# Attention heads on 32 rows each: row tiles in the first layer, all 128 rows in the second, and a later packing of contexts

### What is the reference?

```python
xn = layernorm(x)
# windowed attention, 16 heads of 8
scores = einsum('bqhd,bqwhd->bhqw', Q * scale, Kw)      # |key - query| <= 16
ctx    = einsum('bhqw,bqwhd->bqhd', softmax(where(valid, scores, -1e30)), Vw)
local_out = ctx @ out_w_loc.T + out_b_loc
# experts
hidden = gelu(einsum('bld,efd->blef', xn, w1) + b1)
fused  = sum_top4(gate * (einsum('blef,edf->bled', hidden, w2) + b2))
x = x + attention(xn) + fused
xn = layernorm(x)
x = x + causal_attention(xn) + ternary_ffn(xn)
```

### What does the change do?

Each head gets 32 rows of its own: 8 rows each for the low part and the two others, two rows for the shift (ones on the key side), the rest zero. In the first layer a product of one head then runs on one quarter of the array's rows, and its four neighbours write four banks; in the second layer k1_st keeps its copies for the four key heads and the products run over 128 rows. q_st and k_st shrink and the copies that masked heads go; the shift is added to all rows of q_st instead of being copied to eight. The masks of the natural scores follow the products. Weighing, shift and packing share one bank, and the packing of a tile comes just before the weighing of the next tile.

```diff
-ROWS = SPLIT + SHIFT
+SHIFT_AT = 3 * HD
...
-        k_st = sb("k_st", [P, H, KS], F32R)
+        k_st = sb("k_st", [P, G, KS], F32R)
...
+        PV_BANK = SHIFT_BANK = MISC
+        SHIFT_AT_COL, CTX_AT_COL = 2 * QT, 4 * QT
...
-            pool.wait_ge(cf32_arrived, 16)
-            pool.wait_ge(w1_ready, 1)
-            g.tensor_copy(*own_rows(3)).then_inc(rows_pool, 1)
...
             def context(tile):
-                act.wait_ge(e_full, tile + 1)
+                if tile < NQ - 1:
+                    act.wait_ge(norm_done, 2 * tile + 3)
+                else:
+                    act.wait_ge(e_full, 1)
...
-                if s in (1, 2):
-                    act.wait_ge(stackT_full, half * 4 + 4)
...
-                    for v in range(GH):
-                        ins = nc.scalar.activation(k_st[0:SPLIT, GH * j + v, WIN:WIN + S], ps[0:SPLIT, S_BANK + 3, :],
-                                                   ACT.Copy, scale=head_row[0:SPLIT, v:v + 1])
...
+                every = slice(0, 2 * G)
+                for i in range(TT):
+                    v.tensor_copy(dst(i, q, mid), src(i, q)).then_inc(nat_ready, 1)
+                    v.tensor_copy(dst(i, k, up), src(i, k)).then_inc(nat_ready, 1)
+                    link(v.tensor_copy(dst(i, every, lo), src(i, every)))
+                    v.tensor_tensor(dst(i, q, up), src(i, q), dst(i, q, lo).bitcast(F32), ALU.subtract).then_inc(nat_ready, 1)
+                    v.tensor_tensor(dst(i, k, mid), src(i, k), dst(i, k, lo).bitcast(F32), ALU.subtract).then_inc(nat_ready, 1)
...
             def key_stack(half):
-                j = 2 * half
-                dve.wait_ge(stackT_full, half * 4 + 3)
-                v.tensor_tensor(k_st[0:SPLIT, GH * j:GH * (j + 1), WIN:WIN + S],
-                                ps[0:SPLIT, S_BANK + 2, :].unsqueeze(1).broadcast_to([SPLIT, GH, S]),
-                                head_row[0:SPLIT, :].unsqueeze(2).broadcast_to([SPLIT, GH, S]), ALU.mult
-                                ).then_inc(stack_dve, 1)
+                for n in range(2):
+                    dve.wait_ge(stackT_full, half * 4 + 3 + n)
+                    v.tensor_copy(k_st[:, 2 * half + n, WIN:WIN + S], ps[:, S_BANK + 2 + n, :]).then_inc(stack_dve, 1)
...
             def shift_rows(u):
-                v.tensor_copy(q_st[SPLIT:ROWS, 2 * half:2 * half + 2, QT * tile:QT * tile + n],
-                              ps[SPLIT:ROWS, SHIFT_BANK, 0:2 * n].rearrange("p (a q) -> p a q", a=2)
-                              ).then_inc(shift_ready, 1)
+                mine = q_st[:, 2 * half:2 * half + 2, QT * tile:QT * tile + n]
+                v.tensor_tensor(mine, ps[:, SHIFT_BANK, SHIFT_AT_COL:SHIFT_AT_COL + 2 * n].rearrange("p (a q) -> p a q", a=2),
+                                mine.bitcast(F32), ALU.add).then_inc(shift_ready, 1)
...
             def scores(u):
                 if u == 0:
-                    pe.wait_ge(stack_act, 5)
-                    pe.wait_ge(stack_dve, 1)
+                    pe.wait_ge(stack_act, 4)
+                    pe.wait_ge(stack_dve, 4)
...
                 for a in range(2):
-                    g = 2 * half + a
-                    dst = pair()[0:n, a, :]
-                    mm(dst, identb[0:QT, 0:n], band_q[0:QT, band(tile), :], start=True, stop=False)
-                    ins = mm(dst.rearrange("p (h k) -> p h k", h=GH), q_st[0:SPLIT, g, QT * tile:QT * tile + n],
-                             k_st[0:SPLIT, GH * g:GH * (g + 1), QT * tile:QT * tile + P], start=False, stop=True)
+                    for i in range(GH):
+                        mm(quad()[0:n, i, a * P:(a + 1) * P], q_st[row_tile(i), 2 * half + a, QT * tile:QT * tile + n],
+                           k_st[row_tile(i), 2 * half + a, QT * tile:QT * tile + P], start=a == 0, stop=False, skip_group_check=True)
+                for i in range(GH):
+                    ins = mm(quad()[0:n, i, 0:2 * P], identb[0:QT, 0:n], band_q[0:QT, band(tile), 0:2 * P], start=False, stop=True,
+                             skip_group_check=True)
...
             def scores_t(u):
+                for i in range(GH):
+                    mm(quad()[:, i, 0:2 * n].rearrange("p (a q) -> p a q", a=2), identb,
+                       band_k[:, band(tile), :].rearrange("p (h q) -> p h q", h=GH)[:, 0:2, 0:n], start=True, stop=False)
                 for a in range(2):
-                    g = 2 * half + a
-                    dst = pair()[:, a, 0:GH * n]
-                    mm(dst.rearrange("p (h q) -> p h q", h=GH), identb,
-                       band_k[:, band(tile), :].rearrange("p (h q) -> p h q", h=GH)[:, :, 0:n], start=True, stop=False)
-                    for h in range(GH):
-                        ins = mm(dst[:, h * n:(h + 1) * n], k_st[0:ROWS, GH * g + h, QT * tile:QT * tile + P],
-                                 q_st[0:ROWS, g, QT * tile:QT * tile + n], start=False, stop=h == GH - 1)
+                    for i in range(GH):
+                        ins = mm(quad()[:, i, a * n:(a + 1) * n], k_st[row_tile(i), 2 * half + a, QT * tile:QT * tile + P],
+                                 q_st[row_tile(i), 2 * half + a, QT * tile:QT * tile + n], start=False, stop=a == 1)
...
             def weigh(u):
+                if u % 2 == 0 and u:
+                    context(u // 2 - 1)
...
-                ins = v.tensor_copy(q1_st[SPLIT:ROWS, n, :], ps[SPLIT:ROWS, SMALL_BANK, :])
+                ins = v.tensor_tensor(q1_st[:, n, :], bank(SMALL_BANK), q1_st[:, n, :].bitcast(F32), ALU.add)
...
             def scores1_t(q):
+                masked = parts[0][1] - (KEYS1[n] - 2)
                 for a, (kv, j) in enumerate(parts):
-                    ins = mm(dst, k1_st[0:ROWS, kv, j * P:(j + 1) * P], q1_st[0:ROWS, n, :].rearrange("p (g q) -> p g q", g=G),
+                    ins = mm(t_pair(q)[:, a, :], k1_st[:, kv, j * P:(j + 1) * P], q1_st[:, n, :],
                              start=True, stop=masked < 0)
```

More of the change, by code:

```diff
@@ L35 @@
 KS = WIN + QS + WIN
+RW = 32
 E, TOPK, F = 16, 4, 512
 FC = F // P
-SPLIT = 3 * GW
-SHIFT = 2 * GH
-ROWS = SPLIT + SHIFT
+SHIFT_AT = 3 * HD
 VW = HD + 1
@@ L124, in build @@
         cf32 = sb("cf32", [P, N_CF32])
-        ident, head_row, shift_row, head_mask, gather, pack_rows, iota_e, pick = (
-            cf32[:, CF32[n]] for n in ("ident", "head_row", "shift_row", "head_mask", "gather", "pack", "iota", "pick"))
+        ident, head_rows, head_mask, gather, pack_rows, iota_e, pick = (
+            cf32[:, CF32[n]] for n in ("ident", "head_rows", "head_mask", "gather", "pack", "iota", "pick"))
         turns = sb("turns", [P, N_ROPE])
@@ L182, in build @@
         raw = sb("raw", [P, TT, 2 * P])
-        nat = sb("nat", [P, TT, 2 * G, SPLIT], F32R)
-        q_st = sb("q_st", [P, G, QS], F32R)
-        k_st = sb("k_st", [P, H, KS], F32R)
+        nat = sb("nat", [P, TT, 2 * G, GH * RW], F32R)
+        q_st = sb("q_st", [P, G, S], F32R)
+        k_st = sb("k_st", [P, G, KS], F32R)
         vals = sb("vals", [P, NQ, H * VW])
@@ L224, in build @@
                          for n in range(2))
[L225 to L228, removed]
+        nat_k = nat[:, :, G, :]
+        nat_q = nat[:, 0:SLOTS1, 0:G, :]
+        q1_st = q_st[:, 0:SLOTS1, :]
+        k1_st = k_st[:, :, 0:S]
         nm1 = [nm[:, :, :, :].rearrange("p a b c -> p (a b) c"), sb("nm1", [P, G, P])[:, :, :]]
@@ L278, in bank, with quad, row_tile, by_head @@
             return ps[:, i, :]
[L280 to L285, removed]
+        def quad():
+            return ps[:, S_BANK:S_BANK + GH, :]
+        def row_tile(i):
+            return slice(RW * i, RW * (i + 1))
+        def by_head(t):
+            return t.rearrange("p (i c) -> p i c", c=RW)
         def queries(tile):
@@ L299, in t_pair @@
             return ps[:, a:a + 2, :]
-        N_ZEROED = 14
+        N_ZEROED = 13
         def split_count(s, f):
@@ L372, in _ @@
             g.memset(vals[:, :, :], 1.0).then_inc(zeroed, 1)
-            g.memset(q_st[0:SPLIT, :, S:QS].bitcast(F32), 0.0).then_inc(zeroed, 1)
-            g.memset(k_st[0:SPLIT, :, 0:WIN].bitcast(F32), 0.0).then_inc(zeroed, 1)
-            g.memset(k_st[0:SPLIT, :, WIN + S:KS].bitcast(F32), 0.0).then_inc(zeroed, 1)
+            g.memset(k_st[:, :, 0:WIN].bitcast(F32), 0.0).then_inc(zeroed, 1)
+            g.memset(k_st[:, :, WIN + S:KS].bitcast(F32), 0.0).then_inc(zeroed, 1)
             g.memset(nm[:, :, :, :], 0.0).then_inc(zeroed, 1)
@@ L379, in _ @@
             g.memset(scaled[:, :], 0.0).then_inc(zeroed, 1)
+            spare = nat[:, :, :, :].rearrange("p t j (i c) -> p (t j i) c", c=RW)[:, :, SHIFT_AT:RW]
+            g.memset(spare.bitcast(F32), 0.0).then_inc(nat_zeroed, 1)
+            pool.wait_ge(nat_zeroed, 1)
+            for i in range(TT):
+                ones_at = nat[:, i, G:2 * G, :].rearrange("p j (i c) -> p (j i) c", c=RW)[:, :, SHIFT_AT:SHIFT_AT + 2]
+                g.memset(ones_at.bitcast(F32), 1.0).then_inc(nat_zeroed, 1)
             def low_w1(e):
@@ L415, in _ @@
```

(124 more changed lines are left out.)

31 lines of the change are left out of this document (9 added, 22 removed).

### What does the profiler show before the change?

The page is one execution under the profiler, slowest core; times in us unless marked ns, Lnnn a source line. Parts: engine busy times, 40 slices in busy tenths (PEclk is TensorE's granted clock), DMA queues, the critical chain, the costliest instruction groups (busy, mean ns, idle before and its releaser), DMA issues.

```text
span 233.6 us, 3434 instructions; the slowest of 8 cores (231.2 to 233.6 us)
## 1 busy us (share of the span) xinstructions
PE 216.5 (93%) x1237; PEld 139.5 (60%) x1237; DVE 149.0 (64%) x342; ACT 132.7 (57%) x201; POOL 44.9 (19%) x49
## 2 busy tenths in 40 slices
PE   8479997979999899999999999999898899999993
PEld 8356874746675665756756666465467866653342
DVE  2867739386687866766776676665267777676012
ACT  5614657587967669579677677584610350054650
POOL 7050220222224222422332233224010000000000
PEclk9956999999999999999999999999999999999996
DMA  6796077020216302205422022010000000000000
GB/s 130 123 352 244 6 205 289 0 85 9 90 45 222 95 0 93 58 33 119 171 73 90 3 90 91 0 48 0 0 1 3 0 0 3 0 0 0 1 3 22
DMA packets 7205, 16.33 MB, mean 70 GB/s; under 512 B 899, under 2 KB 1924, under 8 KB 6676
## 3 DMA queue, kind: packets, MB, share of 16 engines
q1 hardware_dynamic: 6724, 15.50, 21.0%
q10 hardware_dynamic: 464, 0.61, 2.0%
HBM read 15.95 MB, written 0.16 MB: 69 GB/s over the span
## 4 chain that ended last, share of the span: by engine, by line
PE 81%; DVE 8%; DMA 5%; issue 3%; ACT 1%; SPq 1%; ACTq 0%
PE ps L1033 18%; PE ps L1009 6%; PE ps L1011 6%; PE ps L1010 6%; DMA wt_cls<-in_wt_cls 5%; PE ps L1127 4%; PE ps L1269 3%; PE ps L1306 3%; PE ps L1317 3%; PE ps L1099 2%; PE ps L1141 2%; PE ps L1100 2%; PE ps L1028 2%; DVE mx L894 2%; PE ps L1124 2%
## 5 line engine op out<-in xcount | busy, mean ns | idle before, releaser
L459 ACT ACTIVATE hid_f<-ps,cols 128x512 f32<-128x512 f32 x64 | 42.5, 677 | 30.6 <-PE ps L1011 30.6
L1033 PE MATMUL ps<-hid_f,w_f 128*128 128x512 f32 x96 | 50.6, 612 | 3.0 <-issue 3.0
L1009 PE MATMUL ps<-xh_t,w_l 128*128 128x512 f32 x64 | 38.7, 604 | 0.0
L385 POOL TENSOR_TENSOR w_l<-w_f,w_h 128x512 fp32r<-128x512 f32 x16 | 20.5, 1281 | 72.5 <-ACT w_h L410 72.5
L448 ACT ACT_TABLE_LOAD x26 | 33.4, 1283 | 0.5
L403 POOL TENSOR_TENSOR acc<-acc,prod 128x512 f32<-128x512 f32 x14 | 17.8, 1270 | 52.3 <-DVE prod L666 52.3
L1011 PE MATMUL ps<-xl_t,w_h 128*128 128x512 f32 x64 | 25.5, 398 | 0.0
L1010 PE MATMUL ps<-xh_t,w_h 128*128 128x512 f32 x64 | 25.4, 397 | 0.0
L1033 PEld LDWEIGHTS ps<-hid_f,w_f 128*128 128x128 f32 x96 | 16.2, 189 | 8.0 <-issue 5.3
L679 DVE TENSOR_TENSOR w_l<-w_f,w_h 128x128 fp32r<-128x128 f32 x16 | 20.1, 1257 | 0.5
L894 DVE TENSOR_REDUCE mx<-ps 128x1 f32<-128x512 f32 (+1 forms) x24 | 15.6, 687 | 6.9 <-PE ps L1271 6.3
(11 more groups left out here) (236 smaller groups left out, 374.7 us busy)
## 6 DMA issues: line engine op xcount, KB each, us to landing
w_f<-in_w SPq DMA_DIRECT2D x32, 256.0 KB, 2.9
gate_b<-gates_scratch SPq DMA_DIRECT2D x4, 1024.0 KB, 7.3
cb<-in_c_b SPq DMA_DIRECT2D x1, 960.0 KB, 11.6
wts<-in_wts SPq DMA_DIRECT2D x1, 672.0 KB
turns<-in_c_rope SPq DMA_DIRECT2D x1, 512.0 KB, 11.2
x_in<-in_x SPq DMA_DIRECT2D x1, 256.0 KB, 3.6
wt_loc<-in_wt_loc ACTq DMA_DIRECT2D x1, 256.0 KB, 5.9
wt_cls<-in_wt_cls SPq DMA_DIRECT2D x1, 256.0 KB, 11.1
```

The lines of the kernel that those rows point to most:

```text
L385: g.tensor_tensor(w1_l[:, e % 2, :], w1_f[:, e % WBUF, :], w1_h[:, e % 2, :].bitcast(F32), ALU.subtract).then_inc(w1_ready, 1)
L459: ins = nc.scalar.activation(hid_f[:, u % RING, :], bank(H_BANK + u % 2), ACT.Gelu, bias=b1[:, u:u + 1])
L1009: mm(dst, w1_l[:, s % 2, fs], xh_t[:, :], start=True, stop=False)
L1033: mm(bank(Y_BANK), w2_f[:, s % WBUF, f * P:(f + 1) * P], hid_f[:, u % RING, :], start=f == 0, stop=f == FC - 1).then_inc(chunk_done, 1)
```

### What were the times without the change?

| | |
|---|---|
| median of 3 runs | 234.35 us (234.19 to 235.65) |
| profiled execution: its time, its span | 235.43 us, 233.6 us on core 1 |
| spans of the 8 cores | 231.2 to 233.6 us |
| mean granted TensorE clock of the cores | 0.971 to 0.980 of full speed |
| TensorE matmul / weight load busy | 216.5 us (93%) / 139.5 us (60%) |
| VectorE / ScalarE / GpSimd busy | 149.0 (64%) / 132.7 (57%) / 44.9 us (19%) |
| chain that ended last | TensorE 81%, VectorE 8%, DMA 5%, issue 3% |

### What did the forecast say?

The prediction took TensorE to bound the kernel from the third expert on. It summed 234.35 - 5.4 (products) - 1.2 (stacks) + 0.5 (second layer) to about 228.3 us, range 224.5 to 233.5.

### What happened to the run time?

Change in run time: -3.0%.

The changed kernel takes 227.54 us (227.32 to 227.92, 4 runs) against 234.40 us; the ratio is 0.9698, with a 95% interval of 0.9662 to 0.9735. That is 6.9 us less, and the forecast of 228.3 us was 0.8 us off. Executions in which one die ran at a lower granted clock are left out of every ratio: two of the five in which GpSimd waits (247.26 and 249.47 us) and one of the four with the masks first (227.96 us).

The account below looks back on a forecast made before the run.

Parts of the forecast that it names:

- TensorE bounds the kernel from the third expert on: From the third expert, TensorE is busy nine tenths or more of nearly every slice; only its time and few waits count.
- The products: First-layer scores: 1.24 us of products become sixteen on 32 rows; some 0.45 us saved in each of twelve units, 5.4 us.
- the switching: Changing the array's shape around a unit's score products: 0.2 to 0.3 us more, beside 0.45 to 0.55 us for the sixteen.
- The maximum on VectorE as a cap: VectorE's maximum must end before the shift's transposes, which caps what the natural scores can give; no size given.
- The stacks: Query and key stacks lose masked copies; 2.9 us of TensorE waits against new waits and finer splitting: 1.2 us net gain.
- The two pauses of TensorE: At the stacks: 1.62 us held by a ScalarE set and a 1.28 us pause from the same congestion, 2.9 us.
- the finer splitting of the raw input: At the stacks: a cost set, with new waits, against the 2.9 us, leaving 1.2 us net; no size of its own.
- The second layer: Second layer keeps its passes; its longer shift and finer splits cost about 0.5 us.

### Why was the prediction right in its sum, and where its steps missed?

The kernel became 6.9 us faster (234.40 to 227.54 us), above all because the sixteen score products of a unit (eight heads on one tile of queries), eight natural and eight transposed, now run on four row tiles of the array that overlap. With the same products put on one tile the kernel took 237.74 us, 10.2 us more than the changed one and 3.3 us more than the kernel before. Slots below are the stretches from one unit's transposed scores to the next one's.

**TensorE bounds the kernel from the third expert on.** It does wherever VectorE's shift, the maximum brought under the queries, is ready in time. In the changed kernel TensorE waited for it in two of the twelve units, 0.58 and 0.78 us.

**The products: 5.4 us, 0.45 us in each of twelve units.** Right in mechanism and near in size. They took 1.24 us before. Now the two groups of eight take 0.32 and 0.36 us, and the first expert product behind each runs later by 0.08 and 0.04 us: 0.80 us, where 0.65 to 0.85 had been estimated with the switching. A slot without a packing fell from 8.91 to 8.50 us, 0.41 us, which makes 4.9 us in twelve units. The Trainium skill says in "TensorEngine Tiling (Array Packing)", Key Properties, that tiles can load weights and multiply in parallel and that a change of the tiling mode drains the array. The trace agrees with the first: eight products took 1.02 us on one tile, 0.58 on two, 0.36 on four. It fits the second: with one more change of shape, the masks ahead of the natural products, an undisturbed slot grew by 0.19 us.

**The packing's new place was not priced at all, and it is the largest term that was missed.** Slots with a packing (the products that gather a tile's contexts) fell from 9.42 to 8.68 us, 0.33 us more than the others. With the packing put back, and GpSimd made to wait so that nothing collides, all five such slots grew by about 0.32 us, 1.6 us together. In the changed kernel one of the five is held by VectorE and is 9.95 us long with the packing at either place, so some 1.3 us remain. The place is shown to be the cause. That it works through the array's shape is inferred: packing and weighing both use column tiles and now stand side by side, and side by side the packing takes 0.19 us to the next product instead of 0.30.

**The maximum on VectorE as a cap.** Named, but given no number, and in two units it bit. It bit because of a collision that no step mentioned: VectorE's multiplication in the normalising took 1.03 and 1.20 us instead of 0.21, ending with a GpSimd instruction that had begun just before. With GpSimd made to wait until the normalising is done, these two slots fell from 9.95 us to 9.20 and 9.04, and the kernel to 0.9621 of the kernel before instead of 0.9698. The Trainium skill says in "SBUF — State Buffer", Who interferes with whom, that a VectorE instruction with two SBUF inputs contends with a GpSimd instruction that reads SBUF, that the port pair they share is an exclusive lock, and that the order of issue decides who blocks. The trace agrees: GpSimd's began at 70.80 us and ended at 72.09, VectorE's began at 71.12 and ended at 72.15. The kernel before had such collisions too, on every core in the third unit and on three of eight cores, the slowest among them, in the eleventh; in the changed kernel every core has them in the third and the fourth. So the slot of the fourth unit grew by 0.62 us (9.33 to 9.95); without the collision it took 9.04. That offsets part of the packing's gain.

**The stacks, the copies of queries and keys laid out for the products: 1.2 us net.** Too small by about 0.3 us. From the first stacks to the first transposed scores the time fell from 18.13 to 16.39 us, of which 0.22 us are the first unit's natural scores. The two pauses of TensorE, 2.9 us, became 0.28 us and a new wait of 1.06 us; the finer splitting of the raw input fell into time that TensorE did not wait for.

**The second layer: 0.5 us slower.** That cost did not appear. The shift that is now added on 128 rows took 0.69 us, and the copy to 8 rows had taken 0.70. The half of the queries that is split first reaches TensorE sooner: its transposes begin 2.02 us after those of the keys instead of 2.18. From the join of the first layer's parts to the end the slowest cores took 60.6 us instead of 61.0, but most of this is the clock. On the core of the kernel before it stood at its lower level, 1.2 GHz, for the last 3.6 us, in which its last two matmuls started, and on that of the changed kernel for the last 1.5 us, in which none did. On the cores where that stretch was 2.3 us or less the kernel before took 60.68 to 60.70 us and the changed one 60.58 to 60.64: 0.1 us less.

So the total came within 0.8 us partly by luck, with terms that were off and partly cancel: the packing (1.3 us of gain, missed), the stacks (0.3 us too small a gain), the second layer (0.6 us too high) and, the other way, the products (0.5 us too large a gain) and the collision in the fourth unit (0.9 us, less some 0.3 us in the eleventh, where the slowest core lost one). These are read from two executions that lie 8.1 us apart where the medians lie 6.9 apart, so the account is good to about 1 us, and what made up that difference stays open.

### What carries over to other kernels?

When a contraction has 32 rows or fewer, four such products on different row tiles are worth more than zeros in a taller stack, but only if neighbours in program order lie on different tiles: with the same products on one tile the kernel was slower (237.74 us) than with the padded ones (234.40 us). Count rounds, not products: one product on each tile makes a round, and a round of the transposed products cost 0.112 us on one, two and four tiles alike. Put matmuls of one tile shape next to each other, masks and packings included: here one change of shape more cost 0.19 us a slot, and a packing away from the weighing 0.32 us. After a change that shortens TensorE's part, look for short VectorE instructions whose length has multiplied: they tell which GpSimd instruction now starts just ahead of them, and one wait may move it.

### What did the runs show of the hardware?

- Transposed products on 32 rows of one tile started 0.112 us apart, as products on 104 rows did (0.112 us): fewer rows alone saved nothing.
- Products on different row tiles started 3 to 4 ns apart. Four tiles in place of one made eight products 2.8 times faster (1.02 to 0.36 us), two tiles 1.8 times (0.58 us).
- One more change of the array's shape in a unit cost 0.17 us in the natural scores (0.72 to 0.89 us), twice the estimate of 0.08 us.
- An instruction of 0.21 us on VectorE grew to 0.69 to 1.31 us behind a GpSimd instruction that had begun 0 to 0.65 us earlier. The maximum, which reads the accumulators, took 1.18 us whether a GpSimd instruction ran beside it or not.
- Adding on 128 rows took no longer than copying to 8 rows (0.69 and 0.70 us for 512 columns).
